# A graph network on one core: one sign column in four made by VectorE as a step of plus or minus a half

**Profile.** One profiled execution on the slowest core, in us unless ns is written; L12 is line 12 of the kernel. 1 busy time (PEld: TensorE's weight loads), 2 busy tenths in 40 slices (PEclk: granted clock), 3 DMA queues, 4 the chain that ended last, 5 costly groups with the idle time before them and its releaser, 6 DMA issues.

```text
span 778.2 us, 32326 instructions
## 1 busy us (share of the span) xinstructions
PE 652.8 (84%) x13129; PEld 579.7 (74%) x13129; DVE 558.0 (72%) x1801; ACT 563.0 (72%) x1565; POOL 418.6 (54%) x412
## 2 busy tenths in 40 slices
PE   0028999999999999999999999999999989198891
PEld 0028888888888888888888888888888875097781
DVE  4856878778777877777787778777777857873233
ACT  0447999999999999999999999999999970101002
POOL 0885677767767766776677767677776300000000
PEclk9977999999999999999999999999999985589795
DMA  9542222222222222222132222222222130100000
GB/s 283 167 152 77 50 62 61 64 47 63 60 61 51 67 59 51 60 59 65 45 66 58 60 51 66 59 52 59 59 67 45 49 78 9 13 4 3 3 4 12
DMA packets 46368, 47.11 MB, mean 61 GB/s; under 512 B 22194, under 2 KB 29617, under 8 KB 45831
## 3 DMA queue, kind: packets, MB, share of 16 engines
q1 hardware_dynamic: 33159, 41.60, 18.4%
q0 software_dynamic: 13056, 3.37, 5.3%
HBM read 39.17 MB, written 5.74 MB: 58 GB/s over the span
## 4 chain that ended last, share of the span: by engine, by line
PE 40%; ACT 40%; DVE 10%; issue 8%; DMA 1%; SPq 1%; ACTq 0%; DVEq 0%
PE bank L724 14%; ACT dense_src L1051 14%; ACT adjacency L1030 9%; ACT z_sb L1042 8%; PE bank L780 7%; PE bank L901 7%; ACT hid_now L1020 5%; PE bank L771 5%; PE bank L740 2%; ACT groups_sb L1056 2%; PE bank L726 2%; DVE conv_to_node L1377 1%; ACT ea_part L1014 1%; DVE ea_left L1253 1%; DMA columns_sb<-in_columns 1%
## 5 line engine op out<-in xcount | busy, mean ns | idle before, releaser
L627 POOL DMA_INDIRECT x_src<-in_x_rows,src_all_sb x408 | 418.4, 1025 | 191.8 <-issue 129.2
L1051 ACT ACTIVATE dense_src<-iota_all,sign_bias 128x128 bf16<-128x128 f16 x816 | 263.3, 417 | 1.5 <-issue 1.5
L724 PE MATMUL bank<-table_parts,src_hot 128*128 128x128 bf16 x3672 | 244.7, 222 | 14.7 <-DVE picked L1283 14.2
L724 PEld LDWEIGHTS bank<-table_parts,src_hot 128*128 128x128 bf16 x3672 | 222.6, 99 | 21.8 <-issue 15.0
L1030 ACT ACTIVATE adjacency<-bank 128x600 fp8e4<-128x600 f32 x204 | 145.9, 715 | 48.0 <-PE bank L780 45.9
L1283 DVE TENSOR_TENSOR picked<-bank,mask 128x512 f32<-128x512 f32 x102 | 70.6, 692 | 121.4 <-issue 78.9
L771 PE MATMUL bank<-x_slot,hid_now 64*65 64x64 f32 x3264 | 142.7, 226 | 16.1 <-ACT z_sb L1042 11.3
L1297 DVE TENSOR_SCALAR dense_key<-iota_all,tile_key 128x150 bf16<-128x150 f16 x816 | 155.4, 262 | 0.0
L771 PEld LDWEIGHTS bank<-x_slot,hid_now 64*65 64x65 f32 x3264 | 117.4, 137 | 31.1 <-issue 25.3
L1042 ACT ACTIVATE z_sb<-bank 65x512 f32<-65x512 f32 x204 | 124.3, 609 | 0.9 <-PE bank L771 0.9
L1265 DVE TENSOR_SCALAR src_hot<-src_l,columns_sb 128x1024 bf16<-128x1024 f16 x204 | 92.7, 497 | 0.0
(11 more groups left out here) (169 smaller groups left out, 447.3 us busy)
## 6 DMA issues: line engine op xcount, KB each, us to landing
stack<-ea_parts SPq DMA_DIRECT2D x306, 48.0 KB
src_l<-l_rows SPq DMA_DIRECT2D x51, 256.0 KB
x_src<-in_x_rows,src_all_sb POOLq DMA_INDIRECT x408
ea_parts<-ea_part SPq DMA_DIRECT2D x9, 544.0 KB, 2.8
ea_flat<-in_edge_attr_flat SPq DMA_DIRECT2D x3, 1088.0 KB, 12.5
dst_all_sb<-in_dst_all SPq DMA_DIRECT2D x1, 408.0 KB, 3.2
tile_bases_sb<-in_tile_bases SPq DMA_DIRECT2D x1, 408.0 KB, 4.7
src_low<-in_side_bases SPq DMA_DIRECT2D x2, 204.0 KB, 5.1
```

Source lines behind the costliest of these rows:

```text
L627: pool.indirect_dma_start(out=x_src[b][:, t, :], out_offset=None, in_=table_x, in_offset=bass.IndirectOffsetOnAxis(ap=src_all_sb[:, UNIT * ...
L724: pe.matmul(gathered_ps(t), src_hot[u % 2][:, c, at:at + P], table_parts[:, c, k, :], start=(c == 0 and k == 0), stop=False, skip_group_ch ...
L1051: ins = act.activation(dense_src[Q % AHEAD][:, t, :], iota_l[:, 0:P], ACT.Sign, bias=sign_bias[:, tile:tile + 1])
```

**Old kernel.**

| what | before |
|---|---|
| median of 3 runs | 776.06 us |
| the profiled execution, time / span | 779.97 us / 778.2 us |
| TensorE busy | 652.8 us (84%) |
| ScalarE busy, of it the signs (816) | 563.0 us (72%), 263.3 us |
| VectorE busy, of it the keys (816) | 558.0 us (72%), 155.4 us |
| GpSimd busy | 418.6 us (54%) |
| signs in the chain that ended last | 14% of the span |
| TensorE / ScalarE / VectorE busy in 300 to 400 us | 95.96 / 91.76 / 77.91 us |
| granted TensorE clock in 300 to 400 us | 1.00 |
| one unit: counts copy after the group sums, 405.48 to 416.75 us | 11.27 us |

**Task.**

```python
# first network: the weights of each edge come from its attributes
h = silu(edge_attr @ W1 + b1)
We = (h @ W2 + b2).reshape(-1, 16, 16)
msg = einsum('ei,eio->eo', x[src], We)
summed = segment_sum(msg, dst); cnt = segment_sum(1, dst)
out = silu(layernorm(summed / max(cnt, 1) + x @ root + bias) + x)
x = layernorm(x + out)
# second network: two rounds of
agg = segment_sum(x[src], dst)
h = relu(((1 + eps) * x + agg) @ wa + ba) @ wb + bb
...
```

**Change tried.** Of the four sign arrays of a quarter ScalarE makes three. VectorE makes the fourth by comparing the column numbers with the source's low bits (`step_from`) and subtracting 0.5, which gives +0.5 or -0.5; the key of that tile is 2 instead of 1, so the product is as before. The order of the work on each engine is otherwise unchanged, and the four steps of a unit, one for each quarter, stand ahead of the keys of their quarter. `step_from` is copied once, ahead of the loop.

```diff
-BY_SIGN = 4
+BY_SIGN = 3
+BY_STEP = 4 - BY_SIGN
...
+        step_from = sb("step_from", [P, QUARTERS, BY_STEP], f32)
...
                 if Q >= AHEAD:
                     dve.wait_ge(counts_summed, Q - AHEAD + 1)
+                for t in range(BY_SIGN, QUARTER):
+                    dve.tensor_scalar(dense_src[buf][:, t, :], iota_l[:, 0:P], step_from[:, Q, t - BY_SIGN:t - BY_SIGN + 1], 0.5,
+                                      ALU.is_ge, ALU.subtract)
                 for t in range(QUARTER):
                     tile = QUARTER * Q + t
-                    ins = dve.tensor_scalar(dense_key[buf][:, t, :], iota_l[:, 0:KEYS], tile_key[:, tile:tile + 1], None, ALU.is_equal)
+                    if t < BY_SIGN:
+                        ins = dve.tensor_scalar(dense_key[buf][:, t, :], iota_l[:, 0:KEYS], tile_key[:, tile:tile + 1], None, ALU.is_equal)
+                    else:
+                        ins = dve.tensor_scalar(dense_key[buf][:, t, :], iota_l[:, 0:KEYS], tile_key[:, tile:tile + 1], 2.0, ALU.is_equal, ALU.mult)
                 ins.then_inc(hots_made, 1)
...
                 dve.tensor_scalar(sign_bias[:, :], src_low[:, :], -1.0, 0.5, ALU.mult, ALU.add)
+                dve.tensor_copy(step_from[:, :, :], src_low[:, :].rearrange("p (n t) -> p n t", t=QUARTER)[:, :, BY_SIGN:])
```

More of the change, by code:

```diff
@@ L89 @@
 CONV_REACH = max(len(r) for r in CONV_REACHED)
-assert GUARDS * GUARD == BLOCKS_C * SLOTS and QUARTER == BY_SIGN and H == 1 << H_BITS and P == 1 << P_BITS and SPLITS * REST <= P and UNIT * TILE_SLOTS == P
+assert GUARDS * GUARD == BLOCKS_C * SLOTS and QUARTER == BY_SIGN + BY_STEP and H == 1 << H_BITS and P == 1 << P_BITS and SPLITS * REST <= P and UNIT * TILE_SLOTS == P
 assert max(len(r) for r in REACHED + CONV_REACHED) * P <= LP and EA_N % EA_CHUNKS == 0 and STACKED <= EA_N // EA_CHUNKS
```

**Predicted.** The prediction took ScalarE and TensorE handing work to and fro as the bound, neither alone the limit. It summed 776.1 - 3 (loop) - 0.5 (last unit) + 0.4 (sources copy) to about 773.0 us, range 768.5 to 776.8 us.

**Effect.** The kernel now needs 0.77% less time.

| what | before | after |
|---|---|---|
| median of 8 runs each | 777.05 us | 771.41 us |
| lowest to highest | 775.34 to 779.57 us | 769.35 to 773.10 us |
| the profiled execution, time / span | 779.97 / 778.2 us | 770.18 / 768.4 us |
| TensorE / ScalarE / VectorE busy in 300 to 400 us | 95.96 / 91.76 / 77.91 us | 96.93 / 83.53 / 84.99 us |
| one unit, mean of 49 | 11.27 us | 11.13 us |

The ratio of the times is 0.9923, with a 95% interval of 0.9903 to 0.9944: about 6 us faster. The unit is taken from one stop of ScalarE for the group sums to the next, over 49 units: 78.45 to 630.88 us before, 77.04 to 622.15 us after. The 49 units took 552.43 us before and 545.11 us after, so the loop gave 7.3 us.

What follows compares the result with a forecast made beforehand.

Steps and rivals of the forecast that it cites:

- A set of three signs instead of four saves about 0.25 us.: On ScalarE, a set of four signs takes 1.17 us, so making only three saves about 0.25 us a set.
- Two of the four sets of a unit are hidden by the stop: On ScalarE, two sign sets precede its 0.93 us wait for TensorE's group sums, so shortening them gains nothing.
- Of the other two sets little is to be had: Between stop and third sums copy: of an apparent 0.5 us a unit, 25 us in all, most is not to be had.
- The copy can begin 0.12 us after those matmuls: Third counts copy on ScalarE can begin at 410.65 instead of 410.71: about 0.06 us a unit, 3 us over 51 units.
- VectorE's steps fit into its idle time.: Four steps a unit cost VectorE about 0.8 us and fit into the 1.55 us it waits before it picks.
- The feared slower rate: On VectorE, steps and two-operation keys might run slower, say 0.1 us more on each of 20 instructions a unit.
- The slow case: VectorE's idle time is used up, picks hold back the gather, about 782 us; slower by over 0.2% had chance 0.12.
- The last unit, without a gather, gives 0.5 us more.: At the loop's end, the last unit has no gather and may give 0.5 us more.
- The copy of the sources ahead of the loop costs 0.4 us.: Ahead of the loop, this copy stands on VectorE's way to the first signs and costs perhaps 0.4 us.

**Why the prediction was right, and where its size was off.**

The main cause: in each unit of sixteen tiles, with a sign array less to make ahead of it, the third copy of counts on ScalarE began 0.14 us earlier, where it met the counting matmuls that it needs, and nothing else in the unit got shorter; 49 units gave 7.3 us in the trace (11.27 to 11.13 us each), and the kernel went from 777.05 to 771.41 us. With one sign less ahead of that copy alone, a quarter of the change, the kernel took 768.93 us, and with all signs and steps left out 770.80 us, so ScalarE's load beyond that one sign did not matter.

- *A set of three signs instead of four saves about 0.25 us.* This was a little low: a quarter of the 1.17 us for which a set of four holds ScalarE is already 0.29 us, and a set of three holds it for 0.88 us (401.26 to 402.14 in the changed kernel), so a sign is worth 0.29 us. The Trainium skill, "ScalarE: Activation LUTs", section "What ACT_TABLE_LOAD costs", puts such an instruction at about 280 ns plus 0.833 ns an element, and the overlap of two in a row at about 93 ns; by that, an estimate, 128 elements take 387 ns and a further one costs 294 ns. The traces agree for a further one (290 ns); one by itself is longer than the estimate, with a mean of 417 ns before and 408 ns after.
- *Two of the four sets of a unit are hidden by the stop, the place where ScalarE stands still until TensorE has made the group sums.* Right. With a sign taken only from those two the kernel took 777.27 us against 777.01 us, and the stop grew from 0.93 to 1.50 us.
- *Of the other two sets little is to be had, since the third counts copy soon meets the counting matmuls.* Right, and the reason why a line with 14% of the chain, of which a quarter was taken away, gave 0.8% of the time. The changed kernel waits 0.32 us there, where before it waited for nothing.
- *The copy can begin 0.12 us after those matmuls, as it does after the group sums, so a unit gains 0.06 us and the loop 3 us.* This is the term of the sum that was mis-sized. The 0.12 us was carried over from another group of matmuls to this one. By the same modelled ends, the copy begins 0.04 us after the counting matmuls (404.82 to 404.86), and 0.12 us after the group sums still (410.77 to 410.89). The gain of a unit was 0.14 to 0.15 us and that of the loop 7.3 us. The step that was off is a difference of two numbers that are nearly equal (0.61 us that the copy took to begin, less 0.55 us that it was thought to need), so an error of 0.08 us in one more than doubled the result.
- *VectorE's steps fit into its idle time.* Right. Its idle time before a pick fell from 1.55 to 1.23 us in the one half of the unit; over the whole kernel it fell by 40.4 us (121.4 to 81.0), or 0.79 us a unit, as the estimate of 0.8 us has it. With the steps left out the kernel took 771.15 us against 771.41 us, no difference that these runs can tell. The feared slower rate did not show: a key with two operations took 265 ns, one with a single operation 262 ns before. The slow case was also put too high, with 20 slower instructions in a unit: only four steps and four keys have a second operation.
- *The last unit, without a gather, gives 0.5 us more.* ScalarE did reach its last sums copy 0.67 us sooner after the last stop (630.88 to 638.90 us before, 622.15 to 629.50 us after). In the profiled execution it was lost again: the next matmuls waited for the transfer of the node features, as in the line below from the timeline of the changed kernel. Before, they had no such wait. With one sign less in a single set of each unit they had none either, and the way from the last stop to the copy of the last group sums took 15.39 us against 15.70 us before, so about 0.3 us can be had.

```profile
630.51 0.79 PE L795 MATMUL bank<-mats_sb,x_node_cols 128*128 128x128 f32 x2 [1.05 <-DMA x_node<-in_x_rows]
```

- *The copy of the sources ahead of the loop costs 0.4 us.* It cost less: the copy itself took 0.37 us, but from the first instruction of the preparation on VectorE to the first one-hot array it is 4.37 us before (33.46 to 37.83) and 4.53 us after (32.49 to 37.02).

The sum from the trace is 7.3 us from the loop, less 0.2 us ahead of it and 0.45 us behind it (from the last stop to the copy of the last group sums 15.70 us before, 16.15 us after), or 6.7 us; the ratio and its interval say 4.4 to 7.5 us of 777.05 us. The two profiled executions lie 9.8 us apart (778.2 and 768.4 us): the other 3 us are the earlier start of the loop and the shorter stretch behind it, and nothing shows that they come from the change.

The forecast time, 773.0 us, came closer than the forecast gain. The sum promised 3.1 us and the medians differ by 5.6 us, nearly twice that. It was taken off a median of three runs, 776.06 us, and that of eight is 777.05 us; off this one it would have been 773.9 us, 2.5 us above the measured 771.41 us instead of 1.6. That share of the closeness is luck.

The Trainium skill, "Perfetto Trace Analysis", section "Identifying the Most-Contended Engine", takes the engine with the highest occupancy as the one to optimize first, judges TensorE by the share of its peak arithmetic that the kernel reaches and by its weight loads, not by how long its matmuls are busy, and ScalarE by its busy share. Before, ScalarE was busy for 91.76 of 100 us and TensorE's weight loads for 86.21 us, so by these two ScalarE is named. Relief of ScalarE did give the gain, but the measurement sets its bound: about 6 us with 204 signs moved, and no more with all 816 gone, when ScalarE's busy time in 200 to 600 us fell from 366.93 to 215.47 us.

**What to carry to other kernels.**

When two engines hand work to and fro, take one period and lay out each point where one waits for the other; a share of the chain is not what can be gained from its line, as the next constraint may stand close behind, here 0.14 us. The relief is worth having only in the piece between two hand-overs where the engine did not wait, and there only up to the time at which its other input is ready; here one instruction in sixteen did all of it. A hand-over time should be taken from the very pair of instructions in question, and where the gain is a small difference of such times, the range should be wide.

**What the runs showed of the hardware.**

The hand-over from TensorE to ScalarE, by the modelled ends of the matmuls, differed with the kind of matmul: 0.12 us after the group sums (32 matmuls in float32), 0.04 us after the counting (4 in bfloat16). For one and the same pair it was steady: from the start of the counting matmuls it was 0.47 us in the changed kernel, in the one with a single set changed and in the two that leave out steps or signs. Whether the difference between the two kinds lies in the chip or in how their ends are modelled is not shown.

The stretch behind the loop, with the same work in all six traces, took between 128.6 us (766.2 - 637.59 with only one set changed) and 131.6 us (before). So a single profiled pair can differ by 3 us there for reasons other than the change.
